# RWKV-6 block with a mixture of experts: the five sums mix + x move to GpSimd, under new engine orders

**Trace summary.** How to read it: one execution, slowest core, us unless ns; L and a number is a source line. 1 busy time by engine, 2 the same in 40 slices (tenths; PEclk the granted TensorE clock), 3 DMA queues, 4 the chain that set the end, 5 groups by cost and what they waited for, 6 DMA issues and landing times. The chain is left out here.

```text
span 1477.8 us, 40640 instructions
## 1 busy us (share of the span) xinstructions
PE 1197.8 (81%) x17686; PEld 901.1 (61%) x17686; DVE 1038.9 (70%) x2274; ACT 717.6 (49%) x1218; POOL 380.8 (26%) x367
## 2 busy tenths in 40 slices
PE   4898999989989989999999861212999999999800
PEld 1465665666667656666666651212989999899700
DVE  5657877876877877788778535766666676666478
ACT  1344455446535544644554422423665756657326
POOL 4001001001100100110011113005576766766322
PEclk8999999999999999999999855555999999999955
DMA  4111221212122121212211104303465646656285
GB/s 118 30 46 30 61 59 47 61 45 59 50 61 60 47 61 45 59 49 61 59 48 45 34 31 162 158 29 102 108 166 139 182 128 167 166 138 177 28 278 185
DMA packets 96034, 132.24 MB, mean 89 GB/s; under 512 B 12912, under 2 KB 75504, under 8 KB 95344
## 3 DMA queue, kind: packets, MB, share of 16 engines
q1 hardware_dynamic: 72432, 91.09, 21.3%
q0 software_dynamic: 14912, 30.16, 8.3%
q10 hardware_dynamic: 8512, 8.39, 1.6%
HBM read 77.43 MB, written 35.39 MB: 76 GB/s over the span
## 5 line engine op out<-in xcount | busy, mean ns | idle before, releaser
L623 POOL TENSOR_TENSOR yrs<-yvar,neghalf 128x8 f32<-128x8 f32 x32 | 53.8, 1698 | 523.3 <-DVE yvar L916 523.3
L307 PEld LDWEIGHTS LV<-R,K 64*32 64x32 f32 x9728 | 107.2, 108 | 93.1 <-issue 49.1
L1576 PE MATMUL YB<-w2h,hh 128*128 128x256 f32 x512 | 145.1, 283 | 0.0
L307 PE MATMUL LV<-R,K 64*32 64x32 f32 x9728 | 120.7, 202 | 28.8 <-DVE K L878 15.8
L1576 PE MATMUL YB<-w2h,hl 128*128 128x256 f32 x512 | 143.9, 281 | 0.0
L1576 PE MATMUL YB<-w2l,hh 128*128 128x256 f32 x512 | 143.9, 281 | 0.0
L1357 POOL DMA_INDIRECT tmp_acc<-yg,tokadd x64 | 116.6, 1822 | 45.7 <-DVE yg L1483 27.1
L1465 DVE TENSOR_TENSOR hl<-hid,hh 128x512 fp32r<-128x512 f32 x128 | 85.8, 690 | 53.2 <-ACT hh L1413 53.2
L838 DVE SCALAR_TENSOR_TENSOR mix<-FB,cols,xx 128x512 f32<-128x512 f32 x160 | 112.4, 744 | 15.2 <-PE FB L356 14.7
L1564 PE MATMUL HB<-xh,w1h 128*128 128x512 f32 x256 | 100.9, 394 | 1.7 <-DVE xl L1453 1.7
L1564 PE MATMUL HB<-xl,w1h 128*128 128x512 f32 x256 | 100.6, 393 | 0.0
(11 more groups left out here) (244 smaller groups left out, 2896.3 us busy)
## 6 DMA issues: line engine op xcount, KB each, us to landing
fw<-in_fc1T SPq DMA_DIRECT2D x16, 1024.0 KB, 7.2
fw<-in_fc2T SPq DMA_DIRECT2D x16, 1024.0 KB, 11.2
tmp_table<-table SPq DMA_DIRECT2D x16, 544.0 KB, 4.7
tmp_acc<-zeros POOLq DMA_DIRECT2D x4, 2080.0 KB, 18.3
xT<-in_xT SPq DMA_DIRECT2D x16, 512.0 KB, 3.8
loras<-lora_h SPq DMA_DIRECT2D x128, 64.0 KB, 2.0
loras<-lora_l SPq DMA_DIRECT2D x128, 64.0 KB, 2.0
xtok<-in_x SPq DMA_DIRECT2D x16, 512.0 KB, 3.9
```

The source lines that it names most:

```text
L307: ins = mm(LV[s0:s0 + w, par, o:o + w], k[i, hp, t0 + s0:t0 + s0 + w], r[i, hp, t0 + tt:t0 + tt + w], start=True, stop=True, tile_position ...
L623: me.did(g.tensor_tensor(yrs[:, j, :], yvar[:, j, :], neghalf[:, :], ALU.pow), "tail", f"yr{j}")
L1576: ins = mm(YB[j // 2][:, half:half + C], h_[:, f, slots], w[:, f, :], start=(f == 0 and i == 0 and j % 2 == 0), stop=(f == FT - 1 and i == 2),
```

**Starting point.**

| | before |
|---|---|
| time, median of 3 runs | 1483.8 us (1480.33 to 1493.29) |
| profiled execution: its time, its span | 1479.51 us, 1477.8 us |
| PE busy in the span | 1197.8 us (81%) |
| DVE busy in the span | 1038.9 us (70%) |
| ACT busy in the span | 717.6 us (49%) |
| POOL busy in the span | 380.8 us (26%) |

**Task.**

```python
xx = concatenate([zeros_like(x[:, :1]), x[:, :-1]], axis=1) - x
xxx = x + xx * maa_x
lora = tanh(xxx @ maa_w1).reshape(B, T, 5, D_MIX)
m = einsum('btfd,fdc->fbtc', lora, maa_w2)
mw, mk, mv, mr, mg = (m[0], m[1], m[2], m[3], m[4])
xw = x + xx * (maa_w + mw)
xk = x + xx * (maa_k + mk)
xv = x + xx * (maa_v + mv)
xr = x + xx * (maa_r + mr)
xg = x + xx * (maa_g + mg)
r, k, v = xr @ Wr, xk @ Wk, xv @ Wv
g = tanh(xg @ gate_w1) @ gate_w2
w = time_decay + tanh(xw @ decay_w1) @ decay_w2
y = _wkv6(r, k, v, exp(-exp(w)), u)
x = layernorm(x + (groupnorm(y) * ln_g + ln_b) * g @ Wo)
...
x = layernorm(x + expert_choice_ffn(x))      # 16 experts
```

**Modification.** The five sums mix + x are issued by GpSimd instead of VectorE, with the same operands and shapes, and a semaphore chain of their own; TensorE and the load of the next xT wait for GpSimd's step in place of VectorE's. The order strings of four engines are new: "pe" has five W pieces instead of six, "dve" loses the five turns of the sums, "pool" gets them.

```diff
--- before.py
+++ after.py
@@ -55,7 +55,8 @@
 ACT_FRONT = ["dg", "k0", "k1", "dec0e", "g0", "dec0", "r0", "r0u", "r1", "r1u", "dec2e", "g1", "dec2", "k2", "r2",
              "v0", "v1"]
 MIX_ORDER = ("g", "w", "k", "r", "v")
-DVE_FRONT = [s for f in MIX_ORDER for s in (f"m_{f}0", f"m_{f}1", f"x{f}")] + ["d", "a1", "r2", "k2", "w2"]
+DVE_FRONT = [f"m_{f}{h}" for f in MIX_ORDER for h in range(HP)] + ["d", "a1", "r2", "k2", "w2"]
+POOL_FRONT = [f"x{f}" for f in MIX_ORDER]
 FB_READER = {j: ("act", "front", j) for j in ("dg", "k0", "k1", "g0", "g1", "v0", "v1")}
 FB_READER |= {f"m_{f}{h}": ("dve", "front", f"m_{f}{h}") for f in MIX_ORDER for h in range(HP)}
 FB_READER |= {"dec0": ("act", "front", "dec0e"), "dec2": ("act", "front", "dec2e"), "r0": ("act", "front", "r0u"),
@@ -86,10 +87,10 @@
 
 AHEAD = {"L": 2, "P": 2, "F": 1, "B": 0, "T": -1, "K": 2, "I": 2, "X": 0, "S": -1, "W": 0}
 TURNS = {
-    "pe": "FBWFWWBWFWFBWFFBTFTFBTFBFTBFBFFBBTBLLTBTFTF",
-    "act": "FTFFTBTBBFFBBFFTTTTLTFFTLFTF",
-    "dve": "FFBFFBBFFTBTBTBTBFTFTBBTBBTBTBFPPFFLFFTLT",
-    "pool": "TTTT",
+    "pe": "FFWBFWWWFFBFFTBFTFBFBTFBTWBFBFBBTBTBLTLFTF",
+    "act": "TFFFTTFFBBBFFBBTTTTTLFFLTTFF",
+    "dve": "FFFTTBBTTBFBBTTBBBBBTBTBTBFPPFLFLTTF",
+    "pool": "FFFTTFTTF",
     "sp": "IXKS",
 }
 
@@ -271,7 +272,7 @@
         order = {("pe", "lora"): ["lora_a", "lora_b"], ("act", "lora"): ACT_LORA,
                  ("dve", "lora"): ["lora_al", "lora_bl"], ("dve", "pre"): ["xx", "xxx0", "xxx1"],
                  ("pe", "front"): PE_FRONT, ("act", "front"): ACT_FRONT, ("dve", "front"): DVE_FRONT,
-                 ("pe", "back"): PE_BACK, ("act", "back"): ACT_BACK,
+                 ("pool", "front"): POOL_FRONT, ("pe", "back"): PE_BACK, ("act", "back"): ACT_BACK,
                  ("dve", "back"): DVE_BACK, ("pe", "tail"): PE_TAIL, ("act", "tail"): ACT_TAIL,
                  ("dve", "tail"): DVE_TAIL, ("pool", "tail"): POOL_TAIL}
         done = {key: sem("_".join(key)) for key in order}
@@ -369,8 +370,8 @@
                 yield
                 mixes("k")
                 yield
-                me.need("dve", "front", "xw", n)
-                me.need("dve", "front", "xg", n)
+                me.need("pool", "front", "xw", n)
+                me.need("pool", "front", "xg", n)
                 out = FB.take(me, "dg", n)
                 for a in range(HP):
                     for f, lo in (("w", 0), ("g", 64)):
@@ -378,7 +379,7 @@
                                  stop=(a == HP - 1), tile_position=(0, lo))
                 me.did(ins, "front", "dg")
                 yield
-                me.need("dve", "front", "xk", n)
+                me.need("pool", "front", "xk", n)
                 for hp in range(HP):
                     chan_major("front", f"k{hp}", n, Wp["k"], mix["k"], hp * P)
                     yield
@@ -387,7 +388,7 @@
                 me.need("act", "front", "dg", n)
                 second(0, "dec0")
                 yield
-                me.need("dve", "front", "xr", n)
+                me.need("pool", "front", "xr", n)
                 for hp in range(HP):
                     chan_major("front", f"r{hp}", n, Wp["r"], mix["r"], hp * P)
                     yield
@@ -400,7 +401,7 @@
                 me.did(level1(), "front", "l1")
                 yield
 
-                me.need("dve", "front", "xv", n)
+                me.need("pool", "front", "xv", n)
                 for j in range(2):
                     out = FB.take(me, f"v{j}", n)
                     for cc in range(2):
@@ -520,7 +521,7 @@
             xT_dram = io["xT"].rearrange("(a p) n -> p a n", p=P)
 
             def load_xT(n):
-                me.need("dve", "front", "xv", n - 2)
+                me.need("pool", "front", "xv", n - 2)
                 sp.dma_start(xT[:, n % 2, :, 1:T + 1], xT_dram[:, :, n * T:n * T + T]).then_inc(xT_in, 16)
 
             load_xT(0)
@@ -616,6 +617,14 @@
             pool.wait_ge(setup_pool2, k)
             g.tensor_copy(masks[:, :, :], maskf[:, :, :]).then_inc(masks_ready, 1)
 
+            def front(n):
+                for f in MIX_ORDER:
+                    me.need("dve", "front", f"m_{f}1", n)
+                    me.arrived(xT_in, 16 * (n + 1))
+                    me.did(g.tensor_tensor(mix[f][:, :, :], mix[f][:, :, :], xT[:, n % 2, :, 1:T + 1], ALU.add),
+                           "front", f"x{f}")
+                    yield
+
             def tail(n):
 
                 for j in range(2):
@@ -630,7 +639,7 @@
                 me.did(g.tensor_tensor(rn[:, :], q3[:, :], nh, ALU.pow), "tail", "rn")
                 yield
 
-            rounds(TURNS["pool"], T=tail)
+            rounds(TURNS["pool"], F=front, T=tail)
 
         @block.scalar
         def _(act):
@@ -837,10 +846,6 @@
                         bank = FB.of[f"m_{f}{hp}", n]
                         me.did(v.scalar_tensor_tensor(mix[f][:, hp, :], bank[:, :], col(MAA[f], hp), xx[:, hp, :],
                                                       ALU.add, ALU.mult), "front", f"m_{f}{hp}")
-                    yield
-                    me.need("dve", "front", f"m_{f}1", n)
-                    me.did(v.tensor_tensor(mix[f][:, :, :], mix[f][:, :, :], xT[:, n % 2, :, 1:T + 1], ALU.add), "front",
-                           f"x{f}")
                     yield
                 me.need("act", "back", "at3", n - 1)
                 me.need("pe", "front", "l1", n)
```

**After the run.** The edit cost 4.0% of the run time.

The kernel after takes 1547.9 us (median of 4 runs, 1546.5 to 1551.1) against 1488.2 us for the kernel before beside it (4 runs, 1480.3 to 1493.3): ratio 1.040, 95% interval 1.036 to 1.043. The forecast of 1463 us missed, its range (1435 to 1492 us) too, and the kernel moved the other way. The profiled execution after took 1546.9 us, with a span of 1545.1 us.

What follows compares the result with a forecast made beforehand. The prediction took TensorE at full clock to bound the changed stage. From 1483.8 us it took 13 us for the filler pairs and 16 us for VectorE's relief, and added 8 us for GpSimd's sums: 1463 us, between 1435 and 1492 us.

Steps and rivals of the forecast that it cites:

- Step 1: In the changed stage TensorE sets the pace: busy 141.62 of 150.00 us at full clock between 250 and 400 us.
- Step 2: On TensorE's queue, one filler pair a round fewer takes off 13 us, if nothing else starts to wait.
- Step 3: VectorE loses five sums, 6.1 us a round; 1 us a round of that comes back, 16 us.
- strongest way to the other side: GpSimd's two-operand reads hold up VectorE's passes, or the reverse: 1.5 us a round of new TensorE idle time, about 1495 us.
- Step 4: Sums on GpSimd, priced from a 2801 ns pass: each mix reaches TensorE 1.6 us later; charged 0.5 us a round, 8 us.

**Why the prediction was wrong.**

**The main cause.** The kernel became 60 us slower (1488.2 to 1547.9 us, 4.0%) mostly because the granted clock of TensorE, which sets the pace of the attention stage, was at its lower level (1.2 instead of 2.4 GHz) for far more of the time. Of twelve middle rounds of that stage, eleven ran at full clock before and five after. Rounds at full clock took almost the same, 51.1 us before and 51.6 us after; the seven others took 54 to 67 us, and they make 39 of the 45 us that the twelve rounds lost. An estimate of the low clock alone, length times (1 - granted clock), gives 34 of these 45 us; the rest is idle time of TensorE. Over whole executions the same estimate gives 195 us for the kernel after and 156 us for the kernel before, so some 40 of the 60 us. The kernel with one filler pair moved shows how time and clock go together without any change of instructions: it took 1515.6 us at a mean clock of 0.893 and 1552.2 us at 0.874, 37 us apart where the estimate says 33, and the runs of after lie at 0.872 to 0.877. What makes the clock fall is not shown.

**Each half of the change costs by itself, in different ways.** With the new engine orders and the sums left on VectorE the kernel took 1531.5 us against 1489.4 us. The rounds at full clock cost nearly nothing there (51.8 against 51.1 us); the low clock is about 31 of the 42 us by the same estimate. With the sums on GpSimd under the old orders it took 1528.7 us. There even the rounds at full clock are longer, 53.2 us, and the low clock is only about 8 of the 39 us. Together the orders suit the move (51.6 us at full clock), so the parts don't add up, but the low clock is there more than with either.

**Step 1, what bounds the stage: TensorE, "at full clock". This is the step that failed.** TensorE did set the pace, and the full clock held as a reading of the kernel before. It was then carried over into the sum as if it were given: the prediction had no term for the clock at all, and that term is about 34 us in twelve rounds, some 40 us in the whole, about twice the 21 us that all its other terms came to.

**Step 2, one filler pair fewer gives 13 us: wrong.** The pairs were counted as work that shortens TensorE's queue when it is left out. The rounds at full clock got no shorter with five pairs than with six (51.6 and 51.8 us, sums on GpSimd or not, against 51.1 us), and three pairs a round added to the kernel after moved them only from 51.6 to 51.8 us, not by 2.5 us: in those places a pair fills time in which TensorE would wait. Where the large matmuls stand may matter more. In the new order TensorE goes from the products of K and v through level one into the output products with nothing but 64-wide matmuls and transposes, where the old order had a pair of 512-wide ones (of the mixes) between; all five long falls of the clock (11 to 18 us) began there. Yet other rounds ran the very same stretch at full clock. With one filler pair moved into this run, the twelve middle rounds of the profiled execution had no long fall, and it took 1515.6 us; but the same execution had two long falls in the same run outside these rounds, and the other runs of that kernel took up to 1552.2 us. So the place of that pair is at best one cause of the falls, and that it is one isn't shown.

**Step 3, VectorE loses 6.1 us a round, of which 1 us reaches TensorE: wrong.** VectorE's busy time fell only from 40.0 to between 37.9 and 39.8 us a round. While GpSimd reads its two operands, VectorE's passes with two operands from the SBUF are held: xx took 3.23 us instead of 1.23 us, the pass over R 0.90 instead of 0.69 us on average (2.22 us when it came into a sum), and the small yvar pass 0.99 instead of 0.17 us, from 100 to 850 us. Per round that is 2.0 + 6 x 0.2 + 2 x 0.8 = some 4.9 us back. With GpSimd only writing for about as long, xx and R were back at 1.23 and 0.69 us and VectorE was busy for 34.3 us a round, so the reads hold these two. And TensorE got nothing of it: it stood idle for 2.9 us a round before and for 4.0 us after. The prediction had the held passes as its strongest way to the other side, with 1495 us for it, a price that lay above its own range. The mechanism was right and its effect on VectorE too, but it isn't what made the 60 us: without the reads, and without adding x, the kernel still took 1526.9 us. The yvar pass stayed at 0.40 us in that run, so a part of its delay comes from something else than reads.

The Trainium skill, page "SBUF — State Buffer", section "Who interferes with whom", says that a VectorE instruction with two SBUF inputs contends with a GpSimd instruction that reads the SBUF and not with one that only writes it. The traces agree: xx took 3.23 us beside reads and 1.23 us beside fills. It also says that tensor_scalar can enter the two-port modes, in which VectorE contends with GpSimd. The yvar pass, a tensor_scalar, took 0.40 us beside fills where it took 0.17 us before, which fits; no run here shows which mode it was in.

**Step 4, the sum takes GpSimd some 2.8 us, 1.6 us more than on VectorE, and TensorE pays 0.5 us a round for it: the sum oversized, the charge about right.** The sum takes 2.2 us, 1.0 us more than on VectorE. TensorE waited for it up to 0.6 us at a time, 8.3 us in the 670 us from 150 to 820 us, or 0.7 us a round of some 55 us; before it had waited for these passes of VectorE for 2.9 us in that time, 0.2 us a round.

What stays open: why the clock falls exactly where it does. It fell in a run of small matmuls, and it fell around issue gaps (TensorE waiting for nothing that the profile shows) of 2.2 to 2.8 us, which the kernel before has too; but one such gap of 2.27 us before was followed by no fall, the kernel after ran the same run of small matmuls at full clock in other rounds, and one and the same program ran at a mean clock from 0.874 to 0.893. How often the long falls came back in its slower executions isn't known, since only the quickest was profiled.

**What to carry to other kernels.**

Where TensorE sets the pace, a new order of the same work can change how long it runs at full clock, so a forecast needs a term for that, or a range that holds it. Cut the trace at a mark of each round and compare the rounds' length and granted clock before judging any wait: rounds at 1.00 that are nearly as short as before (51.6 against 51.1 us) say that the schedule is fine and the clock isn't. An elementwise pass with two SBUF operands that goes from VectorE to GpSimd is not off VectorE: price it as the time freed less the time for which VectorE's own passes are held, which here was 6.1 less 4.9 us a round. And test each half of such a change by itself: here one lost mostly by the clock and the other mostly not.

**What the runs showed that was not expected.**

- The granted clock fell to 0.50 while TensorE was busy nearly without a gap (25.42 us of the 26 us from 384 to 410 us), in a run of small matmuls. The gaps ahead of it were 0.36 and 0.22 us. From 494 to 507 us the same instructions, with gaps of 0.37 and 0.22 us, ran at 1.00 throughout.
- A pass over 8 elements a partition (yvar, 0.17 us) took 2.38 us when it came beside a sum of GpSimd.
- Two executions of one program differed by 37 us (1515.6 and 1552.2 us) with mean granted clocks of 0.893 and 0.874.
- The kernel with the sums on GpSimd under the old orders took 1525.3 and 1526.1 us at mean clocks of 0.896 and 0.897, where the kernel before took 1487 to 1494 us at 0.893 to 0.897: there some 36 us were lost without the clock.
